# A graph network's edge layer on eight cores: who makes the first tiles' y, and when the natural adjacency rows are loaded

### What does this kernel compute?

```python
e_in = concat([x_i, x_j])                    # every pair of nodes
node2edge = relu(e_in @ W_e1 + b_e1)         # = relu(v_i + u_j): the kernel's y
edge2edge = relu(node2edge @ W_e2 + b_e2)    # the kernel's z, after bias and relu
out = einsum('bij,bijh->bjh', adj, edge2edge)
out = relu(out @ W_n1 + b_n1)
out = relu(out @ W_n2 + b_n2)
out = concat([x, out]) @ W_out + b_out
return layernorm(x + out)
```

### Which lines change?

Tiles whose y is made specially are three instead of four. VectorE makes eight nodes instead of sixteen, four each of tiles 0 and 1; ScalarE makes the other halves and all of tile 2, as before. Tile 3 now comes from GpSimd, as the second half of a pair, and ScalarE's ReLU. The adj_nat load is cut into five, one for each group of graphs, and the parts are issued after adjacency chunks 18, 34, 48, 56 and 60 instead of all after chunk 12; TensorE waits for each part ahead of its group's node layer.

```diff
--- before.py
+++ after.py
@@ -19,7 +19,7 @@
 FIRST_TILES = 8
 PAIRED = 3
 POOL_REST = 4
-FIRST_Y = 4
+FIRST_Y = 3
 DVE_FIRST, ACT_FIRST = (0, 1, 4, 5), (2, 3, 6, 7)
 LATE = 2
 RELU_LEAD = (3, 4, 5, 6, 7, 7)
@@ -28,6 +28,7 @@
 LN_EPS = 1e-5
 
 GROUPS = ((0, 1), (2, 3), (4, 5), (6,), (7,))
+NAT_CHUNK = (18, 34, 48, 56, 60)
 PARTS = ((1, 3), (3, 5), (5, 7), (7, 8))
 PE_VU, PE_ROWS = (6, 11, 23, 29), 17
 ACT_VU, ACT_ROWS = ((0, 2), (0, 5), (1, 4), (1, 7)), (1, 1)
@@ -109,7 +110,7 @@
         node_pack_in = sem("node_pack_in")
         out_pack_in = sem("out_pack_in")
         x_in = sem("x_in")
-        adj_nat_in = sem("adj_nat_in")
+        adj_nat_in = [sem(f"adj_nat_in_{g}") for g in range(len(GROUPS))]
         neg_b_set = sem("neg_b_set")
         root_in_set = sem("root_in_set")
         zeros_set = sem("zeros_set")
@@ -227,8 +228,10 @@
                 if c == 6:
                     sp.dma_start(node_sb[:], node_pack).then_inc(node_pack_in, DMA)
                     sp.dma_start(out_sb[:], out_pack).then_inc(out_pack_in, DMA)
-                if c == 12:
-                    sp.dma_start(adj_nat[:], adj_n).then_inc(adj_nat_in, DMA)
+                if c in NAT_CHUNK:
+                    g = NAT_CHUNK.index(c)
+                    some = slice(GROUPS[g][0], GROUPS[g][-1] + 1)
+                    sp.dma_start(adj_nat[:, some], adj_n[:, some]).then_inc(adj_nat_in[g], DMA)
                 if c == 40:
                     store(0)
                 if c == 56:
@@ -354,10 +357,11 @@
             first_y(1, ACT_FIRST)
             first_y(2, range(TJ))
             relu_y(FIRST_Y // 2)
+            relu_y(FIRST_Y // 2 + 1)
             for b in range(B):
                 for p in range(PAIRS):
                     pair = PAIRS * b + p
-                    for n in range(relu_lead(pair - 1) + 1 if pair else FIRST_Y // 2 + 1, relu_lead(pair) + 1):
+                    for n in range(relu_lead(pair - 1) + 1 if pair else FIRST_Y // 2 + 2, relu_lead(pair) + 1):
                         relu_y(n)
                     if b and p == 0:
                         save_firsts(b - 1)
@@ -387,12 +391,12 @@
             nc.vector.memset(quarter_eps[:], 0.25 * LN_EPS).then_inc(eps_set, 1)
 
             dve.wait_ge(first_saved, 1)
-            for tile, nodes in ((0, DVE_FIRST), (1, DVE_FIRST), (3, range(TJ))):
-                for n in nodes:
+            for tile in range(2):
+                for n in DVE_FIRST:
                     j = tile * TJ + n
                     ins = nc.vector.tensor_scalar(y_ring[:, tile // 2, tile % 2 * TJ + n, :], first_ps[:, 0:N],
                                                   first_vu[:, 1, j:j + 1], 0.0, ALU.add, ALU.max)
-                    if n % HALF == HALF - 1 or n % HALF == 1 and nodes == DVE_FIRST:
+                    if n % HALF == 1:
                         ins.then_inc(first_y_dve, 1)
             dve.wait_ge(edge_pack_in, DMA)
             nc.vector.tensor_scalar(neg_b_e2[:], b_e2, -1.0, None, ALU.mult).then_inc(neg_b_set, 1)
@@ -498,11 +502,10 @@
             def z_half(tile, half):
                 pair = tile // 2
                 if tile < FIRST_Y:
-                    if tile != 2:
-                        pe.wait_ge(first_y_dve, 2 * min(tile, 2) + half + 1)
-                    if tile != 3:
-                        pe.wait_ge(first_y_act, 2 * tile + half + 1)
-                elif half == 0 and tile % 2 == 0:
+                    if tile < 2:
+                        pe.wait_ge(first_y_dve, 2 * tile + half + 1)
+                    pe.wait_ge(first_y_act, 2 * tile + half + 1)
+                elif half == 0 and (tile % 2 == 0 or tile == FIRST_Y):
                     pe.wait_ge(y_ready, pair + 1 - FIRST_Y // 2)
                 if tile >= Z_RING:
                     pe.wait_ge(z_free, freed(tile - Z_RING, half))
@@ -526,10 +529,10 @@
                 first, size = GROUPS[g][0], len(GROUPS[g])
                 cols = size * N
                 if layer == 0:
+                    pe.wait_ge(adj_nat_in[g], DMA)
                     if g == 0:
                         pe.wait_ge(node_pack_in, DMA)
                         pe.wait_ge(vu_saved, len(PARTS))
-                        pe.wait_ge(adj_nat_in, DMA)
                     elif g < LAST:
                         pe.wait_ge(norm_step, NORM * g)
                     else:
```

### What did one profiled run look like?

The page is one execution under the profiler, slowest core; times in us unless marked ns, Lnnn a source line. Parts: engine busy times, 40 slices in busy tenths (PEclk is TensorE's granted clock), DMA queues, the critical chain, the costliest instruction groups (busy, mean ns, idle before and its releaser), DMA issues.

```text
span 253.5 us, 3842 instructions; the slowest of 8 cores (249.0 to 253.5 us)
## 1 busy us (share of the span) xinstructions
PE 241.3 (95%) x601; PEld 107.8 (43%) x601; DVE 236.3 (93%) x1334; ACT 234.2 (92%) x900; POOL 223.6 (88%) x75
## 2 busy tenths in 40 slices
PE   5999999999999999999999999999999999999942
PEld 2445544444444443333334454444334445444421
DVE  3997999997999969999999999999999999999971
ACT  5899999997999997999999999999999999999941
POOL 2999999999999999799999999999999999992000
PEclk9999999999999999999999999999999999999975
DMA  4999999899999999999999999999999999500000
GB/s 116 321 313 324 262 324 308 303 325 273 305 315 297 304 317 303 314 349 328 332 357 334 343 325 315 312 331 328 341 343 319 339 326 308 165 24 0 3 5 6
DMA packets 11588, 68.78 MB, mean 271 GB/s; under 512 B 2279, under 2 KB 2665, under 8 KB 3882
## 3 DMA queue, kind: packets, MB, share of 16 engines
q1 hardware_dynamic: 11562, 68.53, 84.7%
HBM read 68.26 MB, written 0.26 MB: 270 GB/s over the span
## 4 chain that ended last, share of the span: by engine, by line
PE 67%; DMA 18%; DVE 12%; ACT 1%; issue 1%
PE z_ps L513 62%; DMA adj_wide<-adj_t 17%; DVE prod L425 8%; DVE z_ps L425 4%; DMA first_pack<-pack 1%; PE node_bank L488 1%; PE node_bank L557 0%; PE node_bank L548 0%; PE node_bank L544 0%; PE node_bank L540 0%; PE act_bank L548 0%; PE act_bank L540 0%; PE act_bank L476 0%; PE node_bank L523 0%; ACT node L332 0%
## 5 line engine op out<-in xcount | busy, mean ns | idle before, releaser
L513 PE MATMUL z_ps<-y_ring,edge_sb 128*128 128x512 f32 x510 | 226.9, 601 | 1.9 <-ACT y_ring L277 1.3
L261 POOL TENSOR_TENSOR y_ring<-vu 128x2048 f32<-128x2048 f32 x56 | 200.1, 3612 | 0.0
L425 DVE SCALAR_TENSOR_TENSOR prod<-z_ps,neg_b_e,adj_wide 128x256 f32<-128x256 f32 x384 | 165.3, 480 | 5.8 <-DMA adj_wide<-adj_t 4.7
L513 PEld LDWEIGHTS z_ps<-y_ring,edge_sb 128*128 128x128 f32 x510 | 92.7, 191 | 124.3 <-issue 64.9
L295 ACT ACTIVATE y_ring<-y_ring 128x2048 f32<-128x2048 f32 x62 | 119.5, 1927 | 0.9 <-POOL y_ring L261 0.7
L304 ACT ACTIVATE prod<-prod 128x128 f32<-128x128 f32 x384 | 105.5, 332 | 8.6 <-DVE z_ps L425 5.0
L425 DVE SCALAR_TENSOR_TENSOR z_ps<-z_ps,neg_b_e,adj_wide 128x128 f32<-128x128 f32 x256 | 80.1, 355 | 0.0
L304 ACT ACTIVATION_READ_ACCUMULATOR prod<-prod 128x1 f32 x384 | 72.6, 191 | 0.0
L425 DVE DVE_READ_ACCUMULATOR z_ps<-z_ps,neg_b_e,adj_wide 128x1 f32 x256 | 36.3, 142 | 0.0
L425 DVE DVE_READ_ACCUMULATOR prod<-z_ps,neg_b_e,adj_wide 128x1 f32 x384 | 32.0, 83 | 0.0
L261 POOL TENSOR_TENSOR y_ring<-first_vu 128x2048 f32<-128x2048 f32 x6 | 21.4, 3611 | 4.4 <-ACT first_vu L350 4.4
(11 more groups left out here) (64 smaller groups left out, 47.1 us busy)
## 6 DMA issues: line engine op xcount, KB each, us to landing
adj_wide<-adj_t SPq DMA_DIRECT2D x60, 1024.0 KB, 33.3
adj_wide<-adj_first SPq DMA_DIRECT2D x8, 512.0 KB, 10.5
adj_nat<-adj_n SPq DMA_DIRECT2D x1, 512.0 KB, 30.3
x_sb<-x_ones SPq DMA_DIRECT2D x1, 260.0 KB
out<-y_out SPq DMA_DIRECT2D x3, 64.0 KB, 30.6
node_sb<-node_pack SPq DMA_DIRECT2D x1, 161.0 KB, 23.8
first_pack<-pack SPq DMA_DIRECT2D x1, 97.5 KB
edge_sb<-edge_pack SPq DMA_DIRECT2D x1, 64.5 KB, 2.2
```

The source lines that it names most:

```text
L261: nc.gpsimd.tensor_tensor(y, each_v, each_u, ALU.add).then_inc(y_sum, 1)
L425: ins = nc.vector.scalar_tensor_tensor(out=prod[:, tile % P_RING, n:last + 1, :] if paired(n) else e, in0=e, scalar=neg_b_e2[:], in1=adj_o ...
L513: nc.tensor.matmul(rows(z), w_e2, rows(y), start=True, stop=True).then_inc(z_ready, 1)
```

### How long did it take before?

| | before |
|---|---|
| time, median of 3 | 252.95 us (252.6 to 281.09) |
| profiled execution, its own time | 255.24 us |
| its span, slowest core (all cores) | 253.5 us (249.0 to 253.5) |
| TensorE busy | 241.3 us, 95% |
| VectorE busy | 236.3 us, 93% |
| ScalarE busy | 234.2 us, 92% |
| GpSimd busy | 223.6 us, 88% |
| bytes moved by DMA | 68.78 MB, mean 271 GB/s |
| adj_nat, issue to landing | 512 KB, 30.3 us |

### Faster or slower?

Run time stayed within half a per cent, down by 0.39%.

| | before | after |
|---|---|---|
| time, median of 20 runs | 252.75 us | 251.62 us (250.96 to 253.03) |
| ratio, 95% interval | | 0.9961 [0.9943, 0.9979] |
| profiled execution, its own time | 255.24 us | 251.01 us |
| spans of the eight cores | 249.0 to 253.5 us | 248.4 to 249.1 us |
| mean of the eight spans | 250.86 us | 248.84 us |

The kernel became faster by 0.4%, 1.13 us. The profiled execution of before is one of its longer ones, so its 253.5 us span makes the difference look larger than it is. Where means of the eight spans are given for the experiments, they leave out the slow executions (one die longer at a lower clock, or a time over 1.5% above the kernel's fastest), and ± is 1.96 standard errors of the difference to the kernel before on the same chip.

What follows compares the result with a forecast made beforehand. VectorE and TensorE nearly full, with the adjacency stream setting VectorE's pace in the first 94 us. The y part was put at nothing and the moved loads at 1.3 us: 252.95 - 1.3, about 251.7 us, range 250.2 to 253.3.

Steps and rivals of the forecast that it cites:

- the 1.3 us: Early adjacency stream: the chunk ending VectorE's wait at 93.58 lands about 1.3 us sooner, 384 KB less at 300 GB/s.
- The stream: First 94 us: adjacency chunks landing set VectorE's pace, with waits of 1.88 and 2.25 us; moving adj_nat gains 1.3 us.
- The first tiles' y: Kernel start: VectorE's edge work begins about 2.1 us sooner, but the gain is spent waiting for ScalarE's sums.
- The step that failed: After VectorE's fifth tile: the y part brings nothing, or costs 0.4 us that later DMA waits absorb.
- The way to the other side: Later pairs: GpSimd's extra work stays to the end and holds them where its lead is short, about 254.3 us.
- GpSimd's extra 1.8 us: Kernel start: GpSimd makes half a pair more ahead of the following pairs, about 1.8 us at 21.45 us for six.
- the ring of four products: VectorE's fifth tile waits in this ring for ScalarE's sums, starting near 16.5 us instead of 16.1.

Runs made afterwards that it cites:

- both kernels with half the stream: Kernel before and changed kernel, each without the second tile of every adjacency chunk from the thirteenth on; ratios 0.9960 and 0.9941 to the kernel before.

### Why was the prediction right in the sum and wrong in one part?

The time, 251.62 us, is where it was forecast (251.7), but one of the two parts was misjudged, and the agreement is partly luck: one share was put too high and another at nothing, and together they come near the 1.3 us that were forecast.

**The stream.** The prediction said that in the first 94 us adjacency chunks landing set VectorE's pace, and that 384 KB of adj_nat fewer ahead of them are worth 1.3 us. The mechanism held. Loading another 512 KB there made the kernel 1.44 ± 0.39 us slower in the mean of its cores. From 50 us on VectorE waited 1.3 to 3.2 us for chunks on the eight cores when only the new y was in, and 0.2 to 1.1 us when only the loads were moved. And in the profiled executions of the kernels before and after TensorE's time from its seventh tile to its last fell from 220.32 to 218.95 us. The size is not one number, though. On a chip where the kernel before took 256.5 us the five loads alone gave 1.00 ± 0.42 us in the mean of the cores; on one where it took 252.6 us, leaving out the second tile of every chunk from the thirteenth on, which removes all waits for chunks after 50 us, gave only 0.40 ± 0.09 us in the mean, and 0.95 us on the slowest core. The prediction worked the 1.3 us out from bytes and rate and charged it in full, on the strength of the waits in the slowest core of one long execution (253.5 us span, where the others had 249.0 to 252.5). The term that was too large for a usual execution is this one.

**The first tiles' y.** It was said to bring nothing: a start 2.1 us earlier, spent in a wait for ScalarE's sums. Measured on one core of each, that came almost as described: the ReLU at 13.73 us (13.8 forecast), the sums at 15.55 (15.6), the fifth tile at 16.95 (16.5). VectorE's edge work began only 1.44 us sooner, as it then waited for TensorE's first z. The step that failed is the one that followed, "this part brings nothing, or costs 0.4 us that the later DMA waits absorb". With the second tile of each later chunk left out in both kernels, the new y made the kernel 0.42 ± 0.10 us faster. No gain of it is seen in the pipeline, where TensorE ended its last z no sooner with it. It is in the last wait of the program, for the last store: 1.0 to 1.1 us on every core instead of 1.5 to 1.9. VectorE's program has eight instructions fewer, and with them went a packet of the instruction queue that ran beside that store. Eight idle writes of VectorE put back into the changed kernel brought packet and wait (1.5 to 1.6 us) back and made it 0.60 ± 0.14 us slower than the same writes on GpSimd did, which brought neither back.

**The way to the other side.** GpSimd's extra 1.8 us was feared to last to the end. Most of it does: in the profiled executions GpSimd finished its last pair at 228.3 us before and 229.6 after, in the mean of the cores. But that is still 8.5 us or more ahead of TensorE's last z, so it holds nothing. The 254.3 us given for this way do not follow from its own terms: 252.95 + 1.8 is 254.75, and with the 1.3 taken off 253.45.

**The main cause of the measured outcome**, 1.13 us less, is two causes of like size: VectorE no longer waits for adjacency chunks behind the moved bytes, and an instruction fetch beside the last store is gone. On the chip where they could be parted the changed kernel was 0.81 ± 0.11 us faster in the mean of its cores and 1.36 us in its slowest (250.98 to 249.62). Taking out the stream's waits accounts for 0.40 us of the mean and 0.95 us of the slowest core, which is the one that such waits make slowest. The new y accounts for the other 0.42 us, and what it takes away is the instruction fetch at the end: the stretch from VectorE's last operation to the end of the span is 2.3 to 2.8 us with the fetch and 1.8 to 2.0 us without, on every core of every profiled execution. That is 0.5 to 0.6 us in the mean, as the eight writes cost; the 0.1 to 0.2 us by which it exceeds 0.42 are within the noise of the two or lost at the start, which is open. That the packet belongs to VectorE's program is shown by the eight writes; how it delays the store is not. The five loads alone were not run on this second chip, so that they are what removed the stream's waits is shown by the waits on the first.

The Trainium skill bears on the fetch. "Runtime: NRT & Kernel Launch", section "Instruction fetch mechanics", says that an engine's instructions are brought in by its own DMA queue in blocks of 16 KiB, 256 instructions, while the current block runs, and that a crossing is mostly hidden. The traces agree in that eight instructions more or less decide whether one more packet is fetched. They differ in size, as the packets of q14 are about 8 KB each (0.17 MB in 21), and this one was not hidden: with it the program ended 0.5 to 0.6 us later.

### What carries over to other kernels?

Look at the last wait as carefully as at the pipeline: in a kernel whose engines all run back to back, half a microsecond at the end is as much as a saved DMA wait, and it may hang on how many instructions an engine's program has. Size a DMA wait by several executions and all cores, not by the slowest core of one profile, and compare the mean of the cores beside the slowest: here it told 0.8 us with ± 0.1. Before a shift of a few tenths of a microsecond in the first tiles is put down to a change, look when TensorE's clock stepped up on each core. When an engine is given an earlier start, follow the first ring that it meets; here the ring of four products gave the start back within four tiles.

### What did the runs show of the hardware?

- An instruction packet of about 8 KB beside the last 32 KB store makes the store's last wait 1.5 to 1.9 us instead of 1.0 to 1.1 us; this parted the kernels on every core without exception. The packet started 0.6 to 0.9 us behind VectorE's last operation, and putting it back by eight VectorE instructions cost 0.56 ± 0.12 us in the mean of the cores.
- The same kernel took 252.6 us on one chip and 256.5 us on another, at the same granted clock of 0.98 to 0.99; the spread between the slowest and fastest core was 2.0 us on the one and 4.6 us on the other.
- Undisturbed by loads, TensorE takes the same time from its seventh tile to its last z, 218.8 to 219.0 us in the mean of the cores in the changed kernel and in both kernels with half the stream; only the first 20 us differ between cores, by up to 1.6 us in one execution.
- TensorE's first products of z came every 0.86 us and, from a moment between 8.6 and 11.8 us that differs from core to core of one execution, every 0.43 us, while the granted clock read 1.00 all the time. This moment set when TensorE passed its seventh tile (18.91 to 20.83 us).
